# Quarter-wise weight splits, early x, spare banks, a mask in four quarters and a new order in an adaLN block

### Which function is being tuned?

```python
mod = (silu(c) @ wmod).reshape(2, 6, 1, 512); sa, ca, ga, sb, cb, gb = mod[:, 0] ... mod[:, 5]
ga, gb = sign(g) * max(|g|, 0.25) for each
h = layernorm(x) * (1 + ca) + sa                       # x: 2 x 1024 x 512, float32
y = conv1d(h, conv_w, 3 taps, 512 -> 3*128) + conv_b   # thirds q, k, v
# blocks of 128 positions, 16 heads of 64: causal softmax attention, wo, then proj 128 -> 512
x = x + ga * attention(y)
h = layernorm(x) * (1 + cb) + sb
base = h @ base_w.T + base_b
probs = softmax(h @ router_w.T); topw, topi = top_k(probs, 2); topw /= sum(topw) + 1e-6
delta = einsum(one_hot(topi) * topw, h @ A.T, B)       # 16 experts of rank 64
x = x + gb * (base + 0.5 * delta)
```

### What does the change do?

Splits signal each part instead of the whole, and the first chunk's convolution waits for the part it reads. Both first x chunks are loaded ahead of the modulation weights, and cw1 and cw2 after one hs each. The residual x of the last two chunks is loaded into the free xa buffers. FFN blocks 13 and 14 (of 0 to 15) accumulate in the two score banks. The last block's G lies in prob, its g16 in p16; hs2's low half, rw and the last addition of the last chunk run on DVE instead of POOL. The mask product of a bank is made by two matmuls of 64 rows and 64 output partitions. The columns of the modulation come by PE transposes. The list is in a new order throughout (its beginning and end are shown).

```diff
-        na:0:0 sil:0:0 halo:0:0 nb:0:0 hs:0:0 na:1:0 row:0:0 cols:0:0 nb:1:0 hs:1:0 sp:0:0 halo:1:0 sp:0:2 vb:0:0
-        c:0:15 sp:0:1 c:0:9 vb:0:1 sp:0:3 c:0:15 sp:0:4 c:0:15 sp:0:5 c:0:6 qk:0:2 c:0:12 qk:0:0 na:2:0 qk:0:5
...
-        fb:6:0 G:6:0 pv:7:2 pv:7:3 gh:6:0 wo:7:0 xr:7:0 pr:7:0 pr:7:1 G:6:1 l2a:7:0 gh:6:1 fl:6:0 fb:6:1 l2b:7:0
-        hs2:7:0 lr:7:0 gbb:7:0 ro:7:0 rw:7:0 G:7:0 fl:6:1 fb:7:0 gh:7:0 G:7:1 gh:7:1 fl:7:0 fb:7:1 fl:7:1
+        halo:0:0 na:0:0 sil:0:0 nb:0:0 na:1:0 hs:0:0 row:0:0 nb:1:0 cols:0:0 hs:1:0 sp:0:0 halo:1:0 c:0:3 sp:0:1
+        c:0:12 sp:0:2 c:0:12 vb:0:0 c:0:3 na:2:0 vb:0:1 c:0:3 sp:0:3 c:0:18 sp:0:4 c:0:6 sp:0:5 nb:2:0 c:0:12 qk:0:0
...
+        lr:6:0 ro:6:0 rw:6:0 wo:7:0 G:6:0 pr:7:1 pr:7:0 l2a:7:0 gh:6:0 fb:6:0 fb:6:1 l2b:7:0 hs2:7:0 G:6:1 gbb:6:0
+        gh:6:1 fl:6:0 lr:7:0 fb:7:1 ro:7:0 fb:7:0 rw:7:0 gbb:7:0 G:7:0 gh:7:0 G:7:1 fl:6:1 gh:7:1 fl:7:0 fl:7:1
...
+        xres = lambda j: xb[:, j % 2] if j < NCH - 2 else xa[:, j % 2]
+        LAST = 2 * NCH - 1
+        F_BANK = {LAST - 2: S[0][0], LAST - 1: S[0][1]}
+        f_bank = lambda i: F_BANK.get(i, F)
+        G_of = lambda i: G[:] if i < LAST else prob[:].rearrange("p h (a r) -> p (h a) r", r=R)
...
 # sync
-                    elif 2 <= j < NCH - 2:
-                        sp.dma_start(xa[:, j % 2], xin[j + 2]).then_inc(ld_xa[j % 2], 16)
+                    elif j >= 2:
+                        sp.dma_start(xa[:, j % 2], xin[j + 2 if j < NCH - 2 else j]).then_inc(ld_xa[j % 2], 16)
...
 # scalar and vector, stage sp
-                        ins = nc.scalar.activation(dst, src, ACT.Copy, scale=scale)
-                    ins.then_inc(split_hi, 1)
+                        nc.scalar.activation(dst, src, ACT.Copy, scale=scale).then_inc(split_hi, 1)
...
-                    dve.wait_ge(split_hi, SP_USE[stage] + 1)
+                    for k, (high, low, src, scale) in enumerate(SPLITS[n][0]):
+                        dve.wait_ge(split_hi, split_first(n) + k + 1)
...
 # vector
+                elif s == "rw" and j == NCH - 1:
+                    dve.wait_ge(ex_ready, j + 1)
...
 # tensor, stage c
-                        if j == 0:
-                            pe.wait_ge(split_lo, split_by(i))
+                    if j == 0 and tap == 0 and (a, b) == (HI, HI):
+                        pe.wait_ge(split_lo, split_first(i) + c + 1)
...
 # tensor, stage s
                     for h in range(2):
-                        nc.tensor.matmul(S[i % len(S)][h][:], ident16[:], mask[:].rearrange("p h k -> p (h k)"), start=True, stop=False)
+                        for g in range(2):
+                            rows = slice(DH * (g ^ h), DH * (g ^ h) + DH)
+                            nc.tensor.matmul(S[i % len(S)][h][DH * g:DH * (g + 1), :].rearrange("p (q k) -> p q k", q=4),
+                                             ident16[rows, rows], mask[rows, h].unsqueeze(1).broadcast_to([DH, 4, P]),
+                                             start=True, stop=False)
...
 # tensor, stages fb and fl
-                        ins = passes(F[:], lambda m: h2[:, m, c, n * P:(n + 1) * P], lambda m: bsw[:, m, c, :],
+                        ins = passes(f_bank(use)[:], lambda m: h2[:, m, c, n * P:(n + 1) * P], lambda m: bsw[:, m, c, :],
```

More of the change, by code:

```diff
@@ L70, in bass_adaln_block @@
[L70 to L74, removed]
@@ L105, in bass_adaln_block @@
-        hs2:7:0 lr:7:0 gbb:7:0 ro:7:0 rw:7:0 G:7:0 fl:6:1 fb:7:0 gh:7:0 G:7:1 gh:7:1 fl:7:0 fb:7:1 fl:7:1
+        halo:0:0 na:0:0 sil:0:0 nb:0:0 na:1:0 hs:0:0 row:0:0 nb:1:0 cols:0:0 hs:1:0 sp:0:0 halo:1:0 c:0:3 sp:0:1
+        c:0:12 sp:0:2 c:0:12 vb:0:0 c:0:3 na:2:0 vb:0:1 c:0:3 sp:0:3 c:0:18 sp:0:4 c:0:6 sp:0:5 nb:2:0 c:0:12 qk:0:0
+        c:0:3 qk:0:1 row:0:2 qk:0:5 qk:0:4 c:0:18 pick:0:0 c:0:3 pick:0:1 sp:0:6 c:0:3 qk:0:7 c:0:12 s:0:0 m:0:0
+        hs:2:0 qk:0:2 na:3:0 e:0:0 row:0:3 nz:0:0 v:0:3 qk:0:3 s:0:1 m:0:1 v:0:2 v:0:1 ph:0:0 qk:0:6 bias:0:0 c:1:15
@@ new lines, in bass_adaln_block @@
+        nb:3:0 c:1:3 e:0:1 c:1:3 halo:2:0 c:1:3 pj:0:0 nz:0:1 c:1:9 xr:0:0 pj:0:1 c:1:6 v:0:0 c:1:3 s:0:2 c:1:12
+        m:0:2 c:1:12 ph:0:1 c:1:9 cols:0:1 c:1:3 sp:0:9 pv:0:0 c:1:6 e:0:2 c:1:12 nz:0:2 pick:0:2 c:1:6 qk:1:1 c:1:6
+        hs:3:0 s:0:3 m:0:3 qk:1:0 ph:0:2 qk:1:5 pick:0:3 qk:1:3 qk:1:4 fbias:0:0 e:0:3 xr:1:0 nz:0:3 pv:0:1 qk:1:7
+        qk:1:2 v:1:3 s:1:0 m:1:0 ph:0:3 halo:3:0 na:4:0 c:2:18 sp:0:7 e:1:0 c:2:15 nz:1:0 c:2:3 pv:0:2 qk:1:6 v:1:2
+        s:1:1 pv:0:3 c:2:3 m:1:1 c:2:3 ph:1:0 c:2:6 pick:0:4 sp:0:8 nb:4:0 c:2:15 e:1:1 c:2:3 nz:1:1 c:2:3 wo:0:0
@@ new lines, in bass_adaln_block @@
+        c:2:3 v:1:1 v:1:0 s:1:2 pr:0:1 pr:0:0 m:1:2 ph:1:1 l2a:0:0 qk:2:4 qk:2:0 pick:0:5 c:2:12 e:1:2 c:2:3 nz:1:2
+        c:2:21 pv:1:0 s:1:3 m:1:3 hs:4:0 qk:2:5 v:2:3 lb:0:0 ph:1:2 qk:2:1 qk:2:3 halo:4:0 qk:2:2 e:1:3 l2b:0:0
+        nz:1:3 lb:0:1 pv:1:1 v:2:1 qk:2:6 c:3:3 hs2:0:0 c:3:9 s:2:0 c:3:3 m:2:0 ph:1:3 pv:1:2 c:3:9 v:2:0 c:3:9
+        sp:0:10 c:3:15 na:5:0 c:3:12 e:2:0 nz:2:0 c:3:6 qk:2:7 c:3:6 lr:0:0 s:2:1 c:3:3 ro:0:0 nb:5:0 c:3:3 m:2:1
+        c:3:3 ra:0:0 c:3:3 rw:0:0 c:3:3 v:2:2 G:0:0 ph:2:0 c:3:3 na:6:0 pv:1:3 c:3:3 sp:0:11 c:3:6 fb:0:0 c:3:3
@@ new lines, in bass_adaln_block @@
+        e:2:1 c:3:3 nz:2:1 c:3:3 qk:3:0 gh:0:0 wo:1:0 v:3:3 G:0:1 qk:3:1 v:3:2 s:2:2 m:2:2 ph:2:1 pv:2:0 gbb:0:0
+        hs:5:0 qk:3:5 gh:0:1 e:2:2 pr:1:0 pr:1:1 nz:2:2 fl:0:0 s:2:3 l2a:1:0 m:2:3 ph:2:2 qk:3:4 v:3:0 pv:2:1
+        l2b:1:0 fb:0:1 c:4:3 e:2:3 c:4:3 halo:5:0 c:4:6 nz:2:3 qk:3:3 c:4:3 qk:3:2 c:4:12 s:3:0 m:3:0 ra:0:1 c:4:6
+        hs2:1:0 c:4:3 ph:2:3 sp:0:12 e:3:0 ra:0:2 nz:3:0 fl:0:1 qk:3:6 qk:3:7 gbb:1:0 pv:2:2 s:3:1 m:3:1 ph:3:0
+        c:4:12 sp:0:13 c:4:3 e:3:1 lr:1:0 ro:1:0 fb:1:0 c:4:6 nz:3:1 c:4:9 nb:6:0 c:4:6 pv:2:3 s:3:2 rw:1:0 v:3:1
@@ new lines, in bass_adaln_block @@
+        G:1:0 qk:4:4 ph:3:1 qk:4:5 wo:2:0 m:3:2 qk:4:1 pv:3:0 gh:1:0 c:4:15 xr:2:0 c:4:6 e:3:2 c:4:3 pr:2:1 c:4:9
+        nz:3:2 c:4:3 qk:4:0 hs:6:0 s:3:3 pr:2:0 G:1:1 m:3:3 ph:3:2 l2a:2:0 qk:4:2 v:4:0 v:4:2 e:3:3 nz:3:3 fl:1:0
+        qk:4:7 v:4:1 c:5:3 halo:6:0 s:4:0 m:4:0 pv:3:1 ph:3:3 c:5:3 gh:1:1 c:5:6 fb:1:1 l2b:2:0 e:4:0 nz:4:0 c:5:3
+        pv:3:2 c:5:12 hs2:2:0 na:7:0 qk:4:3 c:5:3 gbb:2:0 c:5:3 ph:4:0 v:4:3 s:4:1 c:5:3 pv:3:3 m:4:1 fl:1:1 nb:7:0
+        qk:5:1 c:5:3 e:4:1 c:5:12 lr:2:0 c:5:9 ro:2:0 nz:4:1 c:5:6 qk:4:6 c:5:3 rw:2:0 G:2:0 c:5:3 xr:3:0 ph:4:1
@@ new lines, in bass_adaln_block @@
+        wo:3:0 pv:4:0 qk:5:5 qk:5:4 s:4:2 c:5:3 m:4:2 c:5:6 gh:2:0 c:5:6 pr:3:0 pr:3:1 e:4:2 ra:0:3 nz:4:2 c:5:21
+        fb:2:0 hs:7:0 s:4:3 l2a:3:0 G:2:1 m:4:3 qk:5:6 ph:4:2 qk:5:0 qk:5:2 pv:4:1 e:4:3 l2b:3:0 nz:4:3 halo:7:0
+        fl:2:0 v:5:3 qk:5:3 s:5:0 m:5:0 ph:4:3 qk:5:7 fb:2:1 hs2:3:0 c:6:6 e:5:0 c:6:3 nz:5:0 c:6:9 pv:4:2 c:6:9
+        v:5:1 c:6:12 s:5:1 c:6:3 m:5:1 ph:5:0 c:6:6 pv:4:3 c:6:9 gh:2:1 lr:3:0 c:6:3 e:5:1 ro:3:0 c:6:3 nz:5:1
+        wo:4:0 s:5:2 c:6:3 m:5:2 c:6:3 ph:5:1 rw:3:0 v:5:2 c:6:3 e:5:2 fl:2:1 v:5:0 nz:5:2 qk:6:5 qk:6:1 G:3:0 s:5:3
@@ new lines, in bass_adaln_block @@
+        qk:6:4 pv:5:0 qk:6:6 c:6:3 ph:5:2 c:6:3 m:5:3 gh:3:0 c:6:3 gbb:3:0 pv:5:1 qk:6:0 c:6:3 G:3:1 c:6:3 e:5:3
+        nz:5:3 qk:6:3 c:6:9 fb:3:0 c:6:6 pv:5:2 s:6:0 c:6:3 m:6:0 c:6:3 xr:4:0 ph:5:3 gh:3:1 fl:3:0 pr:4:1 pr:4:0
+        fb:3:1 e:6:0 s:6:1 nz:6:0 l2a:4:0 sp:0:14 qk:6:7 l2b:4:0 ra:0:4 ph:6:0 hs2:4:0 m:6:1 qk:6:2 fl:3:1 sp:0:15
+        c:7:15 e:6:1 nz:6:1 c:7:3 gbb:4:0 v:6:0 c:7:9 pv:5:3 c:7:6 s:6:2 m:6:2 c:7:3 ra:0:5 ph:6:1 v:6:2 sp:0:16
+        wo:5:0 c:7:3 xr:5:0 c:7:9 e:6:2 nz:6:2 c:7:24 lr:4:0 ro:4:0 pr:5:1 s:6:3 m:6:3 rw:4:0 G:4:0 qk:7:1 v:6:1
@@ new lines, in bass_adaln_block @@
+        qk:7:0 pv:6:1 pv:6:0 qk:7:4 ph:6:2 qk:7:5 c:7:3 fb:4:0 gh:4:0 e:6:3 G:4:1 pr:5:0 c:7:9 nz:6:3 l2a:5:0 c:7:6
+        v:6:3 xr:6:0 c:7:18 s:7:0 m:7:0 ph:6:3 pv:6:2 l2b:5:0 e:7:0 fl:4:0 nz:7:0 qk:7:3 qk:7:2 s:7:1 fb:4:1 hs2:5:0
+        m:7:1 gh:4:1 ph:7:0 gbb:5:0 pv:6:3 qk:7:6 qk:7:7 v:7:0 e:7:1 nz:7:1 wo:6:0 lr:5:0 ro:5:0 s:7:2 m:7:2 rw:5:0
+        G:5:0 ph:7:1 pr:6:0 v:7:2 pv:7:0 fl:4:1 e:7:2 nz:7:2 pr:6:1 gh:5:0 s:7:3 l2a:6:0 m:7:3 ph:7:2 G:5:1 pv:7:1
+        v:7:1 e:7:3 l2b:6:0 nz:7:3 gh:5:1 fb:5:0 v:7:3 fl:5:0 ph:7:3 pv:7:2 fb:5:1 hs2:6:0 fl:5:1 pv:7:3 xr:7:0
@@ L218, in bass_adaln_block @@
         ident16 = put("ident16", [P, P], BF16)
-        mask = put("mask", [P, 4, P], BF16)
+        mask = put("mask", [P, 2, P], BF16)
         sel = put("sel", [P, 4, NB], F32)
+        ident = put("ident", [2 * QUAD, 2 * QUAD], F32)
         selsum = put("selsum", [P, NB], F32)
@@ L311, in bass_adaln_block @@
         mod_by = lambda *stages: max(M_USE[m, 0, i] for m, i in stages) + 1
-        split_by = lambda *n: max(SP_USE["sp", 0, i] for i in n) + 1
+        split_by = lambda *n: max(split_first(i) + len(SPLITS[i][0]) for i in n)
+        split_first = lambda n: sum(len(SPLITS[i][0]) for i in range(len(SPLITS)) if SP_USE["sp", 0, i] < SP_USE["sp", 0, n])
```

(101 more changed lines are left out.)

70 lines of the change are left out of this document (25 added, 45 removed).

### What did one profiled run look like?

The page is one execution under the profiler, slowest core; times in us unless marked ns, Lnnn a source line. Parts: engine busy times, 40 slices in busy tenths (PEclk is TensorE's granted clock), DMA queues, the critical chain, the costliest instruction groups (busy, mean ns, idle before and its releaser), DMA issues.

```text
span 488.2 us, 10987 instructions
## 1 busy us (share of the span) xinstructions
PE 430.4 (88%) x4082; PEld 277.1 (57%) x4114; DVE 349.9 (72%) x664; ACT 300.6 (62%) x974; POOL 264.8 (54%) x315
## 2 busy tenths in 40 slices
PE   4399998799989999999979999998999998975666
PEld 0175665576767576856657557655765654441322
DVE  4688989789969987998747756897589777334120
ACT  2554589777878697795557767636777764421110
POOL 3102613146476735988458457683468789618421
PEclk9799999899999999999998999998999999897899
DMA  8997864613765657548436694636346475532141
GB/s 319 281 381 309 230 160 85 122 37 63 142 167 126 130 111 174 130 56 152 106 81 126 119 157 119 88 96 136 88 87 121 105 161 118 105 87 74 34 109 43
DMA packets 144901, 65.09 MB, mean 133 GB/s; under 512 B 134704, under 2 KB 134960, under 8 KB 144464
## 3 DMA queue, kind: packets, MB, share of 16 engines
q1 hardware_dynamic: 144704, 64.37, 56.6%
q10 hardware_dynamic: 144, 0.02, 0.1%
HBM read 26.63 MB, written 4.19 MB: 63 GB/s over the span
## 4 chain that ended last, share of the span: by engine, by line
PE 50%; DVE 15%; issue 9%; DMA 8%; ACT 7%; POOL 7%; SPq 4%; POOLq 0%; ACTq 0%; DVEq 0%
PE F L961 15%; PE C L1071 12%; PE C L961 10%; PE W L1129 4%; PE S L1112 3%; ACT prob L671 3%; DMA xb<-in_x_dram 3%; DVE p L876 2%; DVE nm L870 2%; SPq L452 2%; DVE qk L856 2%; DVE xn L919 2%; DVE g L948 2%; POOL G L587 2%; POOL xb L550 2%
## 5 line engine op out<-in xcount | busy, mean ns | idle before, releaser
L1071 PE MATMUL C<-hT,cw 128*128 128x256 f16 x864 | 109.2, 278 | 2.2 <-DVE xb L897 2.2
L1071 PEld LDWEIGHTS C<-hT,cw 128*128 128x128 f16 x864 | 83.4, 99 | 24.9 <-issue 6.3
L671 ACT ACTIVATE prob<-S,nms 128x128 f32<-128x128 f32 x256 | 89.9, 378 | 7.8 <-DVE p L876 7.0
L555 POOL TENSOR_TENSOR prob<-prob,rinv 128x1024 f32<-128x1024 f32 x32 | 61.2, 1912 | 61.4 <-DVE rinv L881 61.3
L961 PE MATMUL F<-btw,gT 128*128 128x512 f16 x384 | 87.9, 387 | 5.2 <-DMA gT<-g 5.2
L961 PEld LDWEIGHTS F<-btw,gT 128*128 128x128 f16 x384 | 37.6, 100 | 51.1 <-DMA gT<-g 6.8
L642 ACT ACTIVATE qk<-C,bqk 128x256 f16<-128x256 f32 x128 | 52.2, 482 | 18.9 <-PE C L961 18.4
L856 DVE SCALAR_TENSOR_TENSOR qk<-C,bqk,qk 128x256 f16<-128x256 f32 x128 | 54.1, 472 | 4.8 <-ACT qk L642 4.7
L671 ACT ACTIVATION_READ_ACCUMULATOR prob<-S,nms 128x1 f32 x256 | 55.6, 217 | 0.0
L961 PE MATMUL C<-cv,pw 128*128 128x256 f16 x384 | 50.5, 276 | 3.7 <-DVE qk L856 2.0
L961 PE MATMUL F<-bsw,h 128*128 128x512 f16 x192 | 46.6, 395 | 5.7 <-DVE ob L955 5.7
(11 more groups left out here) (160 smaller groups left out, 699.0 us busy)
## 6 DMA issues: line engine op xcount, KB each, us to landing
xa<-in_x_dram SPq DMA_DIRECT2D x8, 512.0 KB, 5.0
xb<-in_x_dram SPq DMA_DIRECT2D x8, 512.0 KB, 4.4
out_dram<-xb SPq DMA_DIRECT2D x16, 256.0 KB, 2.0
wmb<-in_wmod_dram SPq DMA_DIRECT2D x1, 3072.0 KB, 19.4
cw_raw<-in_cw_dram SPq DMA_DIRECT2D x3, 768.0 KB, 6.3
raw<-in_cw_dram SPq DMA_DIRECT2D x3, 768.0 KB, 5.2
wma<-in_wmod_dram SPq DMA_DIRECT2D x4, 512.0 KB, 6.2
bt_raw<-in_btw_dram SPq DMA_DIRECT2D x2, 1024.0 KB, 9.5
```

What stands on the lines that cost most here:

```text
L555: nc.gpsimd.tensor_tensor(prob[:], prob[:], rinv[:, i % 2].unsqueeze(2).broadcast_to([P, 8, P]), ALU.mult).then_inc(p_normal, 1)
L671: ins = nc.scalar.activation(prob[:, h], S[i % len(S)][h // 4][:, (h % 4) * P:(h % 4 + 1) * P], ACT.Exp, bias=nms[:, i % 2, h:h + 1], scal ...
L1071: ins = nc.tensor.matmul(bank_c[:, 0:CH], cw[:, i, a, c, tap, :], hT[:, j % 2, b, c, OWN - 1 + tap:OWN - 1 + tap + CH], start=step == 0, s ...
```

### What were the times without the change?

| | us |
|---|---|
| median of three runs | 492.44 (490.63 to 493.06) |
| profiled execution | 490.08 |
| its span in the trace | 488.2 |
| PE (TensorE matmul) busy | 430.4 (88%) |
| DVE busy | 349.9 (72%) |
| ACT busy | 300.6 (62%) |
| POOL busy | 264.8 (54%) |

### What did the forecast say?

PE's own work was taken as the bound between 100 and 420 us, with idle time in the opening and end. Gains of 3 (opening), 4 (mask) and 7 (end), less 1 for the order, gave 492.4 - 13 = 479 us, range 470 to 487.

### Did it help?

New time over old: 0.9603, so faster.

| | before | after |
|---|---|---|
| median, us | 492.75 (490.63 to 494.69, 4 runs) | 474.57 (470.26 to 480.31, 4 runs) |
| ratio after / before | | 0.9603, 95% interval 0.952 to 0.9685 |
| profiled execution, us | 490.08 | 473.74 |
| its span, us | 488.2 | 471.7 |

A forecast was written before the change was run, and what follows sets the result against it.

The forecast's parts named there:

- The end: PE's end waits of 4.00, 4.53 and 3.84 us (bank F, late x's chain, gT): 12.4 us together, 7 counted as gain.
- The middle: The new order there can cost some gain, DVE being busy 87 of 100 us and stopping PE: 1 us off.
- The opening: Quarter waits, with bias products behind the first third, start PE's convolution at about 18 instead of 25.02: about 3 us gained.
- The mask: Before each unit's scores, four quarter products take half of 0.38 us: 0.19 in 32 units, about 6 us, 4 counted.
- The way to the other side: PE waits for DVE at eight chunk seams, 2.5 us each: 20 us against 14 gained, 498 us; slower given 0.05.

### Why was the prediction right, and where its terms were off?

The forecast was 479 us in a range from 470 to 487, with 13 us gained; 474.57 was measured, 18.2 us gained.

The main cause is the two spare banks for FFN blocks 13 and 14, together with a new order that pulls attention forward and leaves FFN work to the end. With the one bank F put back for these blocks, and the rest of the change kept, the kernel took 484.56 us: 10.0 of the 18.2 us were gone. One bank makes a chain: block 13's base products wait until block 12 has left F, the last h2 can't be moved until they have read the one before, and the last routing product waits for h2, idling PE for 4.72 us instead of 0.34. With the old order put back up to the end, and the rest kept, the kernel took 483.1 us: 8.5 were gone.

- The end, forecast at 7 us from PE's three waits there: the waits were the right ones, one was put down to the wrong cause, and the size was low. From the last output projection of attention to the end it took 58.2 us before and 49.9 after, 8.3 less, though the new order had moved 2.75 us of base products behind that point; with the old order, where the work is equal, it took 47.5, 10.8 less. In two other kernels with the changed end (one with full mask products, one with the last convolution weights loaded earlier) it took 52.9 and 52.8, because 24 products ran 3 us longer at a lower clock, so at equal work the end gained 8 to 11. PE's idle time in the end fell from 15.2 (1.08 + 4.00 + 4.53 + 0.88 + 3.84 + 0.88) to 7.7 us (1.09 + 2.94 + 0.34 + 3.29), and products behind the vanished waits got shorter too: the last routing products took 1.76 us behind a wait of 4.53, and 1.02 behind 0.34. The prediction put the 4.53 us down to the last chunk's late x; with x early and one bank the wait was 4.72, so it was the bank's. With all parts of the end undone the kernel took 486.99 us, 12.4 more than with them; early x, the second G buffer and DVE's work for POOL are left with about 2.4 beyond the banks.
- The middle: this is the term that came out the other way. The prediction said that the new order can cost some of the gain, because DVE is busy for 87 of 100 us (that was read between 100 and 200 us; between 200 and 300 it was 74.7), and took 1 us off. Instead the way from the first to the last score products shrank from 361.5 to 347.1 us. Part of that is FFN work put off and part the mask. With the old order up to the end and everything else as changed it stayed at 360.8, and the kernel took 483.1 us, 8.5 more than with the new one (by the profiles 3.5 of that arose by the first scores, where the last convolution weights came late for the old order). PE idled as long with either order, 20.8 and 19.6 us between 60 and 420, but the granted clock was 0.98 with the old one and 1.00 with the new. Order and end work together: against the kernel before, everything but the new end gained 3.9 us, everything but the new order 7.8, all together 18.2. FFN work put off costs nothing only where spare banks let it fill PE's waits: from the last score products to the end it took 74.9 to 78.7 us in three kernels with the banks, 87.6 with one bank, 90.1 with the whole end undone.
- The opening, forecast at 3 us: too much. Convolution starts at 18.51 as forecast (18), but the bias products now stand behind it and wait for the third part of the convolution weights until 25.93, and the first scores come at 49.69 against 49.52. Of four other kernels with the same opening, one profile had them at 49.4 and three at 47.6 to 47.8 us, so the term is 0 to 2. It counted PE's first start; what decided was the bias products behind it, which took 2.78 us in those three and 4.2 to 4.4 in the other two. With that third part loaded earlier the first scores came at 47.73, no earlier than in those three.
- The mask, forecast at 6 us with 4 counted: the saving per unit came as forecast and the 4 lies within what was measured, but the reading behind them was off. The prediction took 0.38 us for both full products and halved it to 0.19; 0.38 was one of them. With full products put back, a unit's mask took 0.53 us before its scores instead of 0.34. The difference is 0.19 as forecast, in each of 32, but the quarters take 0.34 and not half of the full products' time, so this agreement is luck. The kernel took 477.77 us, 3.2 more (5.9 by the ratios to the kernel before), and the way from the first scores to the last output projection was 2.0 to 4.4 us longer: PE idled for 17.1 us between 60 and 420 instead of 19.6, so part of the freed time became waits. With the old order and everything else changed, quarters included, that way took 380.6 us, 380.5 before, so there no gain shows.
- The way to the other side, 2.5 us lost to DVE at each chunk's seam, didn't come: between 60 and 420 us PE idled for 19.6 us after, 20.9 before.

That the sum came near is in part luck: the opening was sized too high by 1 to 3 us, the end too low by 1 to 4, and the order gave instead of taking.

### What carries over to other kernels?

A reordering and the buffers that let it run are one change: undo both, and each singly, before crediting either. At the end of a kernel look for banks whose last reader is done, and follow what a bank's wait holds up in turn (here the reuse of h2, and through it the routing). Time freed on the busiest engine arrives only as far as the others keep up: here 2.0 to 4.4 of 6.1 us in the new order, and none that shows in the old. Two orders with the same idle time can differ in the clock that their waits leave behind, so compare the granted clock as well as the idle time.

### What did the runs show of the hardware?

The same opening code ran its 24 float32 bias products in 2.78 us in four profiles and in 4.17 and 4.35 in two; a product took 486 to 511 ns with the early load and 486 to 847 in the changed kernel. The granted clock from 24 to 30 us was 0.72 in the two slower ones, a mean of both levels, and 1.00, the upper level, in the others. PE had idled for 2.65 and 2.36 us ahead of the slower ones and for at most 1.19 ahead of the others. With the later start that moved the first scores by 2 us.

Likewise block 14's 24 products in the end took 5.35 us after a wait of 3.29 in the changed kernel, but 8.31 after 3.33 with full mask products and 8.24 after 3.39 with the early load. The granted clock over these products was 1.00 in the first and 0.63 and 0.64 in the others, so waits of nearly the same length left the clock at either level. The Trainium skill, "TensorE: Matmul & The Clock Gate", Part 1, says that how many products run at the lower clock differs between runs of one kernel. These profiles agree as far as they go: the kernels differ elsewhere but have the same code here, and they differ by 3 us at one place. Three runs of the changed kernel itself took 470.26, 473.74 and 475.40 us at mean granted clocks of 0.993, 0.986 and 0.977.

In the middle, the kernel before ran 21 convolution products in 3.92 us behind a wait of 2.24, where 24 of them took 2.80 elsewhere, and 24 low-rank products in 7.03 us, where 24 took 5.35, one group behind a wait of 2.68:

```profile
255.10 3.92 PE L1071 MATMUL C<-hT,cw 128*128 128x256 f16 x21 [2.24 <-DVE xb L897]
415.33 1.02 PE L961 MATMUL C<-arw,h 128*128 128x80 f16 x24 [2.68 <-issue]
416.18 7.03 PE L961 MATMUL F<-btw,gT 128*128 128x512 f16 x24
```

Between 100 and 420 us its granted clock was 0.98, the changed kernel's 1.00.
